# Attention kernel of four graph layers: second score product instead of transposed exponentials, GpSimd mask

### Which function is being tuned?

```python
q, k, v = split_heads(h @ Wq.T + bq), split_heads(h @ Wk.T + bk), split_heads(h @ Wv.T + bv)
scores = einsum('bhqd,bhkd->bhqk', q, k) / sqrt(32)
scores = where(adj == 0, -inf, scores)          # the same (512, 512) adj for all graphs and heads
attn = softmax(scores, axis=-1)
out = einsum('bhqk,bhkd->bhqd', attn, v) @ Wo.T + bo
x = layernorm(x + out)                          # then three more graph layers of the same kind of shape
```

### What was edited?

The exponentials are no longer transposed. The row maximum of each query is split into two float16 parts, turned onto one row by TensorE (`shift_T`), copied (`shift_row`) and sent by DMA into two extra rows of the packed queries, beside two rows of a constant in the packed keys. A second score product (`turned_scores`, 98 rows, keys on partitions, 512 queries along the row) then gives the shifted scores already turned. ScalarE takes their exponential straight out of PSUM into `pT`. GpSimd multiplies its bits, read as int32, by a 0 or 1 mask (`mask_exp`). The first exponential stays, for the row sum alone. `times_v` takes 512 queries at once in place of 256. `pT` becomes a ring of 16 units, the values have two buffers, the packed operands three; the scaling of `xr` on GpSimd goes; and all slots are drawn anew, 512 of them per step, with the last one in the fifth step of a graph (2416) where it was in the fourth (254 of 64 per step).

```diff
-SLOTS = 64
+SLOTS = 512
+POOL_MASKED = (0, 1, 2, 3)
...
-            def exp_scores(b, u):
+            def sum_exp(b, u):
                 act.wait_ge(z_ready, count(UNITS, b, u + 1))
-                act.wait_ge(pt_done, count(UNITS, b, u - RING + 1))
...
-            def evict_pt(b, u):
...
-                act.activation(pT[:, grp % 2, g, :, P * (t % 2):P * (t % 2) + P],
-                               pt_ps[u % 2][:].rearrange("p (k q) -> p k q", k=NT), ACT.Copy).then_inc(pt_ready, 1)
+            def exp_turned(b, u):
+                act.wait_ge(sT_done, count(UNITS, b, u + 1))
+                if u % 4 == 0:
+                    act.wait_ge(pv_done, max(0, (UNITS * b + u - TURNED) // 4 + 1))
...
+                act.activation(pT[:, pT_slot(b, u), :], sT_ps[u % 2][:], ACT.Exp, scale=SCORE).then_inc(pT_exp, 1)
+
+            def shift_row(b, c):
+                act.wait_ge(row_done, count(NC, b, c + 1))
+                act.wait_ge(row_loaded[c], count(64, b))
+                act.activation(row16[:, c, :], side_bank("m", c)[0:8, :], ACT.Copy).then_inc(row_ready, 1)
...
-            def scale_xr(b):
...
+            def mask_exp(b, u):
+
+                k = turned_unit(u)[0]
+                pool.wait_ge(pT_exp, count(UNITS, b, u + 1))
+                pool.wait_ge(maskT_ready, len(POOL_MASKED))
+                pool.tensor_tensor(pT_bits[:, pT_slot(b, u), :], pT_bits[:, pT_slot(b, u), :],
+                                   maskT[:, POOL_MASKED.index(k), :], ALU.mult).then_inc(pT_ready, 1)
...
+            def shift(b, c):
+
+                own = nmax[:, HALF * c:HALF * c + HALF].rearrange("p (g t) -> p t g", t=NT)
+                dve.wait_ge(z_ready, count(UNITS, b, HALF * (c + 1)))
+                dve.tensor_scalar(shift_f[:], own, 1.0 / (SCORE * ROW), TOP, ALU.mult, ALU.min).then_inc(shift_step, 1)
...
+                dve.tensor_scalar(shift16[:, c, :, :, 0], shift_f[:], -TOP, None, ALU.max).then_inc(shift_step, 1)
...
+                dve.tensor_tensor(shift16[:, c, :, :, 1], shift_f[:], shift16[:, c, :, :, 0],
+                                  ALU.subtract).then_inc(shift_ready, 1)
...
+            def load_shift(b, c):
...
+                for g in range(4):
+                    sp.dma_start(qkp[SUM:SUM + 2, 0, pack_slot(b, c), g, :],
+                                 row16[2 * g:2 * g + 2, c, :]).then_inc(row_loaded[c], 16)
...
-            def transpose_p(b, u):
-                pe.wait_ge(p_ready, count(UNITS, b, u + 1))
-                pe.wait_ge(pt_ready, count(UNITS, b, u - 1))
-                for k in range(NT):
-                    mm = pe.transpose(pt_ps[u % 2][:, P * k:P * k + P], p[:, u % RING, P * k:P * k + P], ident[:])
-                mm.then_inc(pt_done, 1)
...
+            def shift_T(b, c):
...
+                for t in range(NT):
+                    mm = pe.matmul(bank[0:8, P * t:P * t + P], shift16[:, c, t].rearrange("p g w -> p (g w)"), ident16[:],
+                                   start=True, stop=True)
+                mm.then_inc(row_done, 1)
+
+            def turned_scores(b, u):
+                k, g, c = turned_unit(u)
...
+                pe.wait_ge(pT_exp, count(UNITS, b, u - 1))
...
+                pe.matmul(sT_ps[u % 2][:], qkp[:, 1, pack_slot(b, c), g, P * k:P * k + P],
+                          qkp[:, 0, pack_slot(b, c), g, :], start=(k in POOL_MASKED), stop=True).then_inc(sT_done, 1)
+
+            def times_v(b, part):
+
+                c, k = divmod(part, NT)
+                if k in POOL_MASKED:
+                    pe.wait_ge(pT_ready, masked(b, 4 * part + 3))
...
+                for g in range(4):
+                    h = 4 * c + g
+                    mm = pe.matmul(o_ps[DH * g:DH * g + DH, :], v[:, b % 2, k, DH * h:DH * h + DH],
+                                   pT[:, pT_slot(b, 4 * part + g), :], start=(k == 0), stop=(k == NT - 1))
+                mm.then_inc(pv_done, 1)
```

More of the change, by code:

```diff
@@ L36 @@
 FAR = -3.0e38
+ROW = 16384.0
+TOP = 6.0e4
+PE_MASKED = ()
+POOL_MASKED = (0, 1, 2, 3)
 LAYERS = (0, 1, 2, 3)
-UNIT = range(0, SLOTS, 2)
-SETUP_SLOTS = [2, 8, 16, 22, 28, 34, 40, 46, 52]
+UNIT = range(0, SLOTS, 16)
+POOL_UNITS = [u for u in range(SLOTS // 16) if u % 16 // 4 in POOL_MASKED]
+SETUP_SLOTS = [16, 64, 128, 176, 224, 272, 320, 368, 416]
 WHEN = {
[L44 to L53, removed]
[3 rows of a table removed]
[L57 to L61, removed]
[5 rows of a table removed]
@@ new lines @@
+    "sync": {"load_xt": [46], "pack": [508, 738], "load_shift": [967, 1021], "load_xr": [1453], "store": [2416]},
+    "gpsimd": {"mask_exp": [924, 940, 956, 972, 988, 1004, 1020, 1036, 1052, 1068, 1084, 1100, 1117, 1133, 1148,
+               1164, 1181, 1196, 1212, 1228, 1244, 1260, 1276, 1292, 1308, 1324, 1340, 1356, 1372, 1388, 1404, 1420],
+               "split_xt": [303], "scale_xt": [250], "split_qk": [382, 455, 590, 695], "shift_xr": [1490],
+               "split_x1": [1628], "add_bias1": [1692], "split_x3": [2078], "add_bias3": [2120], "rsqrt": [1591,
+               1761, 2055, 2175]},
@@ new lines @@
+    "scalar": {"sum_exp": [555, 571, 586, 602, 618, 634, 650, 666, 682, 698, 714, 730, 746, 762, 778, 794, 810, 826,
+               843, 858, 874, 890, 906, 923, 938, 954, 970, 986, 1002, 1018, 1034, 1050], "exp_turned": [856, 872,
+               888, 904, 920, 936, 952, 968, 984, 1000, 1016, 1032, 1049, 1065, 1080, 1096, 1112, 1128, 1144, 1160,
+               1176, 1192, 1208, 1224, 1240, 1256, 1272, 1288, 1304, 1320, 1336, 1352], "xt_high": [249], "qk_high":
+               [334, 386, 500, 529], "shift_row": [770, 1036], "v_evict": [704, 734], "r_evict": [974, 1278],
[3 rows of a table added]
@@ new lines @@
+    "vector": {"row_max": [512, 529, 544, 560, 576, 592, 608, 624, 640, 656, 672, 688, 704, 720, 736, 752, 768, 784,
+               800, 816, 833, 849, 864, 880, 896, 912, 928, 944, 960, 976, 992, 1008], "shift": [770, 1035],
+               "evict_qk": [322, 355, 377, 458], "sum_inverse": [857, 1074], "normalise": [1180, 1441], "o_low":
[3 rows of a table added]
+               "logit_max": [1820], "logits": [1849, 1855, 1872, 1921], "wh_low": [1856, 1902], "eT_low": [1874,
+               1927, 1935, 1942], "add_yo": [1939, 1971], "mean_var2": [1972], "apply2": [1998, 1999], "xT_low3":
+               [2022, 2036], "ax_low3": [2061, 2068], "add_mi3": [2085, 2089], "add_mj3": [2118, 2126], "mean_var3":
+               [2135], "apply3": [2171, 2190]},
@@ L86, in build @@
     UNITS = H * NT
-    GROUP = 8
-    LAST = 3
-    assert (NT, NC, DH, 2 * UNITS) == (4, 2, 32, SLOTS)
+    HALF = UNITS // NC
+    LAST = max(s for slots in WHEN.values() for name in slots.values() for s in name) // SLOTS
+    assert (NT, NC, DH, 16 * UNITS) == (4, 2, 32, SLOTS)
     SCORE = 1.0 / DH ** 0.5 / (XS * XS)
-    HALF = N // 2
     RING = 4
-    assert UNITS % RING == 0
+    TURNED = 16
+    PACKS = 3
+    assert UNITS % RING == 0 and TURNED % 4 == 0
     with ExitStack() as ctx:
@@ L109, in build @@
         mask = sb("mask", [P, NT, N], BF16)
+        maskT = sb("maskT", [P, len(POOL_MASKED), N], I32)
+        farT = sb("farT", [P, max(1, len(PE_MASKED)), N], BF16)
+        ident_b = sb("ident_b", [P, P], BF16)
         aT = sb("aT", [P, NT, N], F16)
@@ L131, in build @@
         HIGH, LOW = {"q": 1, "k": 2}, {"q": 0, "k": 3}
-        qkp = sb("qkp", [3 * DH, 2, H, N], F16)
-        v = sb("v", [P, NT, D], F32)
+        SUM = 3 * DH
+        qkp = sb("qkp", [SUM + 2, 2, PACKS, 4, N], F16)
+        v = sb("v", [P, 2, NT, D], F32)
         z = sb("z", [P, RING, N], F32)
         nmax = sb("nmax", [P, UNITS], F32)
-        p = sb("p", [P, RING, N], F32)
+        shift_f = sb("shift_f", [P, NT, 4], F32)
+        shift16 = sb("shift16", [P, NC, NT, 4, 2], F16)
+        row16 = sb("row16", [2 * 4, NC, N], F16)
         sum_p = sb("sum_p", [P, UNITS], F32)
@@ L139, in build @@
         rinv = sb("rinv", [P, NT, 4, DH], F32)
-        pT = sb("pT", [P, 2, 4, NT, HALF], F32)
+        pT = sb("pT", [P, TURNED, N], F32)
+        pT_bits = pT[:].bitcast(I32)
         o16 = sb("o16", [P, N], F32)
@@ L181, in build @@
         s_ps = [ctx.enter_context(nc.psum_tensor(f"s_ps{i}", [P, N], F32)) for i in range(2)]
-        pt_ps = [ctx.enter_context(nc.psum_tensor(f"pt_ps{i}", [P, N], F32)) for i in range(2)]
+        sT_ps = [ctx.enter_context(nc.psum_tensor(f"sT_ps{i}", [P, N], F32)) for i in range(2)]
         o_ps = ctx.enter_context(nc.psum_tensor("o_ps", [P, N], F32))
@@ L200, in build @@
         v_done, v_ready = sem("v_done"), sem("v_ready")
-        s_done, z_ready, p_ready, pt_done, pt_ready = (
-            sem("s_done"), sem("z_ready"), sem("p_ready"), sem("pt_done"), sem("pt_ready"))
+        s_done, z_ready, p_ready = sem("s_done"), sem("z_ready"), sem("p_ready")
+        shift_step, shift_ready, row_done, row_ready = (
+            sem("shift_step"), sem("shift_ready"), sem("row_done"), sem("row_ready"))
+        row_loaded = [sem(f"row_loaded{c}") for c in range(NC)]
```

(110 more changed lines are left out.)

85 lines of the change are left out of this document (41 added, 44 removed), and 19 rows, old and new, of the table WHEN.

### What does the profiler show before the change?

One profiled execution on the slowest core, in us unless ns is written; L12 is line 12 of the kernel. 1 busy time (PEld: TensorE's weight loads), 2 busy tenths in 40 slices (PEclk: granted clock), 3 DMA queues, 4 the chain that ended last, 5 costly groups with the idle time before them and its releaser, 6 DMA issues. The chain is left out here.

```text
span 1314.3 us, 30237 instructions
## 1 busy us (share of the span) xinstructions
PE 1210.6 (92%) x10208; PEld 875.2 (67%) x10208; DVE 1121.6 (85%) x2914; ACT 955.0 (73%) x2132; POOL 403.3 (31%) x327
## 2 busy tenths in 40 slices
PE   3878999999999999999999999999999999999765
PEld 1545767777676776767677676767677676766543
DVE  2867989989888998989898898989899898989764
ACT  3878867868686887868688786968868696877221
POOL 2214043241514324151422415142342515122302
PEclk9989999999999999999999999999999999999877
DMA  7212112002121200212121011212111121100000
GB/s 219 51 56 57 26 42 55 20 26 57 41 58 41 57 22 22 57 41 58 41 58 29 29 43 41 58 41 57 41 30 30 41 58 41 41 17 18 1 17 16
DMA packets 56759, 57.66 MB, mean 44 GB/s; under 512 B 7328, under 2 KB 51488, under 8 KB 56608
## 3 DMA queue, kind: packets, MB, share of 16 engines
q1 hardware_dynamic: 56608, 55.74, 15.7%
HBM read 22.15 MB, written 8.39 MB: 23 GB/s over the span
## 5 line engine op out<-in xcount | busy, mean ns | idle before, releaser
L473 ACT ACTIVATE pT<-pt_ps 128x512 f32<-128x512 f32 x512 | 304.8, 596 | 115.5 <-PE pt_ps L928 110.5
L464 ACT ACTIVATE p<-z,nmax 128x512 f32<-128x512 f32 x512 | 369.1, 721 | 8.6 <-DVE nmax L667 7.9
L667 DVE CUSTOM_DVE_ANT_0 z<-s_ps,mask 128x512 f32<-128x512 f32 x512 | 342.0, 682 | 13.3 <-issue 9.3
L928 PE MATMUL pt_ps<-ident,p 128*128 128x128 f32 x2048 | 311.2, 274 | 1.8 <-ACT pT L473 1.7
L928 PEld LDWEIGHTS pt_ps<-ident,p 128*128 128x128 f32 x2048 | 257.0, 142 | 53.3 <-issue 5.5
L921 PE MATMUL s_ps<-qkp 96*128 96x512 f16 x512 | 197.5, 386 | 28.4 <-DVE nmax L667 26.5
L943 PE MATMUL o_ps<-pT,v 128*32 128x256 f32 x2048 | 134.6, 386 | 2.8 <-ACT pT L473 2.8
L422 POOL TENSOR_SCALAR ve<-mv 128x4 f32<-128x4 f32 x64 | 12.4, 193 | 337.4 <-DVE mv L717 337.4
L722 DVE TENSOR_SCALAR res<-res,mv,rstd 128x256 f32<-128x256 f32 x256 | 102.1, 461 | 14.1 <-POOL rstd L426 14.1
L401 POOL TENSOR_TENSOR qk<-qk 128x512 f16<-128x512 f32 x64 | 75.0, 1172 | 106.1 <-ACT qk L486 106.1
L383 POOL TENSOR_TENSOR xt_l<-xt,xt_h 128x1024 f16<-128x1024 f32 x16 | 34.3, 2143 | 234.3 <-ACT xt_h L479 234.3
(11 more groups left out here) (123 smaller groups left out, 2596.1 us busy)
## 6 DMA issues: line engine op xcount, KB each, us to landing
qkp<-qk SPq DMA_DIRECT2D x384, 64.0 KB, 2.1
xt<-xT SPq DMA_DIRECT2D x16, 512.0 KB, 5.3
xr<-x SPq DMA_DIRECT2D x16, 512.0 KB, 4.1
out<-res SPq DMA_DIRECT2D x16, 512.0 KB, 3.2
zm<-adj SPq DMA_DIRECT2D x1, 1024.0 KB, 8.7
eT<-adjT SPq DMA_DIRECT2D x1, 1024.0 KB, 10.7
pT<-wq SPq DMA_DIRECT2D x1, 256.0 KB, 2.9
pT<-wk SPq DMA_DIRECT2D x1, 256.0 KB, 3.2
```

The lines of the kernel that those rows point to most:

```text
L464: act.activation(p[:, u % RING, :], z[:, u % RING, :], ACT.Exp, bias=nmax[:, u:u + 1], scale=-1.0, accum_out=sum_p[:, sum_column(u):sum_co ...
L473: act.activation(pT[:, grp % 2, g, :, P * (t % 2):P * (t % 2) + P], pt_ps[u % 2][:].rearrange("p (k q) -> p k q", k=NT), ACT.Copy).then_in ...
L667: dve.tensor_tensor_reduce(z[:, u % RING, :], s_ps[u % 2][:], mask[:, t, :], -SCORE, -FAR, ALU.add, ALU.min, nmax[:, u:u + 1]).then_inc(z_ ...
L928: mm = pe.transpose(pt_ps[u % 2][:, P * k:P * k + P], p[:, u % RING, P * k:P * k + P], ident[:])
```

### What were the times without the change?

| | |
|---|---|
| time, median of 3 runs | 1317.48 us (1316.32 to 1320.59) |
| profiled execution | 1316.09 us, span 1314.3 us |
| TensorE (PE) busy | 1210.6 us (92%) |
| VectorE (DVE) busy | 1121.6 us (85%) |
| ScalarE (ACT) busy | 955.0 us (73%) |
| GpSimd (POOL) busy | 403.3 us (31%) |

### Faster or slower?

Run time went up by 13.3%.

The changed kernel takes 1492.86 us (median of 4 runs, 1490.64 to 1494.42) where the kernel before takes 1317.6: the ratio is 1.1325, with a 95% interval of 1.13 to 1.1351. The change costs 175 us.

A forecast was written before the change was run, and what follows sets the result against it. TensorE was taken to set the end, busy 92% of the span; giving back 113 us there would give about 1205 us. With 30 us given back for waits and drain: 1235 us, 8 times in 10 between 1165 and 1325.

The forecast's parts named there:

- TensorE sets the pace before the change: From the fifth of 40 slices to the 37th, TensorE is busy 92% of the span, VectorE 85%, GpSimd 31%.
- the busiest engine of the changed kernel: VectorE, at 1121.6 us, becomes busiest, with TensorE near 1100 us and GpSimd close behind.
- a second score product in place of four transposes gives 113 us back on TensorE: Attention units: a 0.22 us score product replaces 0.44 us of transposes, saving about 0.22 us in each of 512 units.
- one product costs 1172 ns: GpSimd's 128x512 mask costs as much as its float subtraction of that shape; 512 masks add 600 us.
- GpSimd comes to 986 us: GpSimd gains 600 us of masks, loses 17.1 us of scaling, and stays below the other engines.
- The strongest way to a slower kernel: GpSimd's integer product takes 2.34 us: masks 1200 us, other work 386 us, kernel about 1620 us; no separate chance given.
- the sum that left VectorE at its 1121.6 us: VectorE's busy time in the changed kernel was taken as 1121.6 us, its figure from the profile before.
- cost little: The turned maxima, needed for the second score product, were said to cost little; no size was given.
- The allowance of 30 us: Added to the time for three engines near their limit waiting for one another, and a longer drain from the fifth step.

### Why was the prediction wrong?

The forecast was 1235 us, between 1165 and 1325, and faster with a chance of 0.74; the changed kernel takes 1492.86 us.

**The main cause.** While one of the 512 integer products runs on GpSimd, 1.29 us on average, VectorE instructions of some forms do not finish: operations by a scalar and copies from SBUF to SBUF, and operations with two inputs in SBUF. They stand until the product ends, and the profile counts the standing as VectorE's busy time. A step on four elements takes 1.19 to 1.20 us in the 15 graphs where a product runs beside it, and ends 0.02 to 0.03 us after the product; in the one graph where none runs it takes 0.17. So VectorE goes from 1121.6 to 1371.8 us and becomes the engine that sets the pace, 387 us busy of 400 in the middle of the run. Without the products, with that mask left out, the same kernel takes 1306.57 us and VectorE 1202.9; with products whose results nobody uses it takes 1494.09; with the layer-norm scaling alone in a form that does not wait (it also sums, and leaves out the product with the inverse deviation), 1411.17; with each product cut into two halves, 1443.33.

**That TensorE sets the pace before the change: right for the kernel before, not after.** Before, TensorE was busy for 388 of 400 us in the middle and VectorE for 361. That left VectorE less than 10% of slack, and it was used up at once. The forecast itself named VectorE as the busiest engine of the changed kernel, which came true, but left it at the busy time that it had before.

**That a second score product in place of four transposes gives 113 us back on TensorE: sound in kind, smaller in the profile, and worth little.** Without the products TensorE's busy time is 1128.3 us, 82 less than the 1210.6 before. The time falls by only 10 us, from 1316.34 measured beside it to 1306.57, since VectorE, at 392 of 400 us, already sets the pace there. In the changed kernel TensorE's 1182.4 us also hold a lower granted clock, 0.96 in the middle of the run where it was 1.00.

**That one product costs 1172 ns and GpSimd comes to 986 us: nearly right, and beside the point.** A product took 1293 ns on average, GpSimd 1032.4 us. The strongest way to a slower kernel was said to be a product of twice that length, for a time of 1620 us; at 10% over the estimate, it was not that.

**The step that failed** is the sum that left VectorE at its 1121.6 us. It took GpSimd's work to cost GpSimd alone, and the turned maxima to "cost little", without a price. It was mis-sized by 250 us: about 169 us from the products (93 of them in the layer-norm scaling, 228.4 against 135.6 us), and 81 us that remain without them. Those 81 are mostly waits as well, for other work of GpSimd. The three steps that split the turned maxima take 56.2 us without the products; 96 instructions at the 0.18 us that one takes undisturbed would be 17. A four-element step of the graph attention went from a mean of 164 to 1951 ns, because in the new order it starts beside GpSimd's addition of the output bias (2.36 us) in 13 of the 16 graphs. The layer-norm scaling takes 135.6 us in place of 102.1. Two other groups lost 21 us. The allowance of 30 us for engines that wait for one another was a guess at a cost of another kind.

**The profile before had shown it.** The layer-norm scaling of 128x256 has a mean of 461 ns there, but its shortest is 395, its median 407 and its longest 2424. The 228 of the 256 that overlap no GpSimd instruction take 395 to 417 ns. The 15 that take more than 425 ns all overlap one, and each ends 0.15 us after the end of one. The statistics of the same tile stayed at 418 ns. The group's mean of 461 ns hid that.

A better choice is measured too: with the mask added on TensorE the same new order takes 1327.22 us, 0.9% over the kernel before. The second score product by itself gains next to nothing here while VectorE is that full.

### What carries over to other kernels?

Before work is moved to an idle GpSimd, look at which VectorE instructions go from SBUF to SBUF, and compare the shortest, median and longest of each form. A wide spread in one shape (395, 407 and 2424 ns here) can be time spent waiting for GpSimd; whether the long ones overlap a GpSimd instruction, and end just after it, tells. Not every form waits: here the reciprocals and the layer norm's statistics kept their lengths beside the products, and so, within 2%, did the groups with an operand in PSUM. Where VectorE has little slack, an idle GpSimd is not free. Shorter GpSimd instructions (1443.33 in place of 1492.86 us) or a VectorE form that does not wait (1411.17 us) limit the loss. A saving on the busiest engine is worth only as much as the slack of the second busiest: here VectorE had 39 of 400 us left, and the change took most of that even without the products.

### What did the runs show of the hardware that was not expected?

- A VectorE instruction on four elements per partition, 0.17 us by itself, takes 1.19 us beside a running product, and ends 0.02 to 0.03 us after it. Beside products of half the width its median is 656 ns in place of 1195.
- A reciprocal of the same size, also from SBUF to SBUF, takes 177 to 179 ns in all 16 graphs, in 14 of them beside GpSimd's instructions.
- The scaling of 128x256 that also sums has a median of 534 ns and a spread of 23 ns, and 82 ns more for the read of the sum, while the plain form is 395 ns at best and 777 at the median beside the same 512 products: the form that is slower alone is the faster one there.
- After TensorE had stood for 2.85 us in the changed kernel, three products of 512 columns started 0.22 us apart, at 702.76, 702.98 and 703.20 us. From 703.50 on they started 0.42 to 0.43 us apart, at 703.93, 704.35 and 704.78: the lower of the clock's two levels, 1.2 in place of 2.4 GHz. The granted clock of 703.20 to 705.20 us is 0.53. From 400 to 800 us it is 0.96, where it was 1.00 before the change.
